# Pieces of the first expert around the third search, half of the third tile's logits, and the order of the row halves

**Profile.** The page is one execution under the profiler, slowest core; times in us unless marked ns, Lnnn a source line. Parts: engine busy times, 40 slices in busy tenths (PEclk is TensorE's granted clock), DMA queues, the critical chain, the costliest instruction groups (busy, mean ns, idle before and its releaser), DMA issues.

```text
span 310.9 us, 6807 instructions
## 1 busy us (share of the span) xinstructions
PE 292.0 (94%) x2149; PEld 252.9 (81%) x2151; DVE 229.5 (74%) x801; ACT 153.4 (49%) x282; POOL 194.7 (63%) x246
## 2 busy tenths in 40 slices
PE   8999998999999999999997779999999999998990
PEld 3999897999999999999872239898989888888990
DVE  0669999888878888888877877767676767338450
ACT  1357646355555555554554225363636353577720
POOL 8200334467878787787733445768787878859831
PEclk9999999999999999999999999999999999999997
DMA  7995002971000000001101321554656565624110
GB/s 256 353 375 197 3 0 79 382 250 35 36 34 34 34 34 34 34 34 67 38 34 70 136 67 36 174 167 179 198 181 198 190 196 177 209 62 143 53 65 19
DMA packets 21769, 37.79 MB, mean 122 GB/s; under 512 B 2416, under 2 KB 14960, under 8 KB 21360
## 3 DMA queue, kind: packets, MB, share of 16 engines
q1 hardware_dynamic: 19184, 31.16, 28.9%
q0 software_dynamic: 2560, 6.31, 6.6%
HBM read 31.17 MB, written 6.29 MB: 120 GB/s over the span
## 4 chain that ended last, share of the span: by engine, by line
PE 78%; DVE 10%; POOL 5%; issue 3%; ACT 2%; ACTq 0%; POOLq 0%; DVEq 0%
PE pair L1178 68%; PE pair L1254 4%; PE pair L1228 2%; DVE cmpb L994 2%; POOL w1p L508 2%; POOL out_dram L529 2%; PE pair L1266 1%; PE pair L1422 1%; DVE sm L851 1%; DVE wneg L765 1%; DVE pair L1028 1%; POOL G L498 1%; DVE ok L1011 1%; POOL pr L278 0%; POOL yT L514 0%
## 5 line engine op out<-in xcount | busy, mean ns | idle before, releaser
L1178 PE MATMUL pair<-yT,w1p 128*128 128x256 f32 x384 | 54.0, 290 | 0.3 <-POOL yT L514 0.3
L1178 PE MATMUL pair<-Bm,pT 128*128 (+1 forms) x384 | 50.4, 287 | 0.2 <-ACT pT L603 0.2
L1178 PEld LDWEIGHTS pair<-yT,w1p 128*128 128x128 f32 x384 | 48.4, 190 | 1.2 <-POOL yT L514 0.5
L1178 PE MATMUL pair<-Am,xTp 128*128 (+1 forms) x192 | 48.3, 400 | 0.0
L1178 PEld LDWEIGHTS pair<-Bm,pT 128*128 128x128 f32 x384 | 47.1, 191 | 0.4 <-issue 0.4
L1178 PE MATMUL pair<-w2s,hT 128*128 128x256 f32 x192 | 47.1, 389 | 0.0
L278 POOL TENSOR_TENSOR pr<-pr,rs 128x1024 f32<-128x1024 f32 (+1 forms) x16 | 31.3, 1954 | 24.4 <-DVE rs L858 15.3
L508 POOL TENSOR_TENSOR w1p<-w1s,w1p 128x512 fp32r<-128x512 f32 x32 | 40.0, 1273 | 5.4 <-ACT w1p L669 5.3
L1178 PEld LDWEIGHTS pair<-Am,xTp 128*128 128x128 f32 x192 | 34.9, 188 | 7.0
L1178 PEld LDWEIGHTS pair<-w2s,hT 128*128 128x128 f32 x192 | 33.8, 190 | 4.3
L714 ACT ACTIVATE hT<-pair,b1s 128x256 f32<-128x256 f32 x48 | 20.2, 471 | 33.8 <-PE pair L1178 33.8
(11 more groups left out here) (153 smaller groups left out, 573.5 us busy)
## 6 DMA issues: line engine op xcount, KB each, us to landing
w1s<-w_dram SPq DMA_DIRECT2D x8, 1024.0 KB, 5.3
w2s<-w_dram SPq DMA_DIRECT2D x8, 1024.0 KB, 5.9
rows_scratch<-row SPq DMA_DIRECT2D x16, 256.0 KB, 2.0
xs<-x_dram SPq DMA_DIRECT2D x1, 2048.0 KB, 17.2
xTs<-xT_dram SPq DMA_DIRECT2D x1, 2048.0 KB, 18.9
wk_s<-wk_dram SPq DMA_DIRECT2D x1, 1024.0 KB, 5.3
wv_s<-wv_dram SPq DMA_DIRECT2D x1, 1024.0 KB, 7.5
wqT_s<-wqT_dram SPq DMA_DIRECT2D x2, 512.0 KB, 9.0
```

The source lines that it names most:

```text
L1178: return nc.tensor.matmul(out_, l, r, start=start, stop=stop)
```

**Old kernel.**

| what | before |
|---|---|
| time, median of 3 runs | 313.43 us (312.89 to 315.13) |
| time of the profiled execution | 312.71 us |
| its span | 310.9 us |
| TensorE busy (matmuls) | 292.0 us, 94% |
| VectorE busy | 229.5 us, 74% |
| GpSimd busy | 194.7 us, 63% |
| ScalarE busy | 153.4 us, 49% |
| share of TensorE in the chain that ended last | 78% |
| share of VectorE in it | 10% |

**Reference program.**

```python
# x: (2, 1024, 256), ctx: (2, 64, 256), 16 heads of 64; 8 experts, F = 1024
q = layernorm(x) @ Wq / 8;  k = ctx @ Wk;  v = ctx @ Wv
attn = einsum('bqhd,bkhd->bhqk', q, k)
attn = softmax(einsum('bhqk,hi->biqk', attn, Wth1))
attn = einsum('bhqk,hi->biqk', attn, Wth2)
x = x + einsum('bqhd,hdc->bqc', einsum('bhqk,bkhd->bqhd', attn, v), Wo)

feat = layernorm(x).reshape(2048, 256)
scores = layer_norm(feat, g, b) @ centroids.T
for e in range(8):                      # each expert takes the 256 best of the tokens left
    s = where(taken, -inf, scores[:, e])
    _, idx = top_k(s, 256);  taken[idx] = True
    rows = feat[idx]
    h = gelu(layer_norm(rows, g, b) @ w1[e] + b1[e]) @ w2[e] + b2[e]
    out[idx] = rows + h
x = x + out
```

**Patch.** Half of the third tile's logits (`logits(s, ..., 0)` at step 2) stands ahead of the transposes of the first tile's probabilities. The statistics of the second half of the tokens' rows and their variances go from the preparation into steps 2, 3 and 4 of VectorE's attention pipeline, and their square roots on GpSimd from step 0 to step 5; the loop starts at step 7 instead of 5. ScalarE makes both rounded halves of an expert's rows first and the full copies after them. For the first expert, the rounded products of piece 0 come ahead of the second search's last totals, those of piece 2 and the rests of both behind them, then piece 1, the spreading of the scores and piece 3; half of the rows' rest is made by VectorE instead of GpSimd. Its later pieces and its `down` pieces are spread anew over the third search, and one `up` piece of the second expert comes ahead of the third search's ranks instead of behind them. Fillers (`keep_busy`) at rounds 6 and 7 of the second search go from three to one and to none.

```diff
@@ -191,6 +191,7 @@
         e_w1h, e_w1l = sem("w1_high"), sem("w1_rest")
         e_w2 = [sem("w2_even"), sem("w2_odd")]
         e_g = [sem(f"gathered{i}") for i in range(GB * ST)]
+        e_yD = sem("first_rows_rest_dve")
         e_gT, e_yT, e_yl, e_h, e_hs = sem("rows_transposed"), sem("rowsT_copied"), sem("rowsT_rest"), sem("hidden_in_psum"), sem("hidden_made")
         e_w2h, e_hh, e_pin, e_pout = sem("w2_high"), sem("hidden_high"), sem("w2_in_psum"), sem("part_split")
         e_o, e_rb, e_fin = sem("expert_out"), sem("residual_bias"), sem("rows_final")
@@ -248,7 +249,7 @@
         def par(t, u, lag):
             return (u - lag) % 2
 
-        A_FIRST, A_LOOP, A_LOOP_END, A_LAST = -1, 5, 15, T + 4
+        A_FIRST, A_LOOP, A_LOOP_END, A_LAST = -1, 7, 15, T + 4
 
         DRAIN = T
         SLOTS = E + 3
@@ -453,8 +454,8 @@
                     nc.gpsimd.tensor_tensor(xTp[:, 1, v, :].rearrange("p (c n) -> p c n", c=CC), xTs[:, :, ds(t * P, P)],
                                             xTp[:, 0, v, :].bitcast(f32).rearrange("p (c n) -> p c n", c=CC),
                                             ALU.subtract).then_inc(s_xTs, 1)
-                if isinstance(s, int) and s in (-1, 0):
-                    x_root(s + 1)
+                if isinstance(s, int) and s in (-1, 5):
+                    x_root(0 if s < 0 else 1)
                 t = s - 1
                 if live(t):
                     v = par(t, u, 1)
@@ -509,8 +510,8 @@
                                         ALU.subtract).then_inc(e_w1l, 1)
 
             def y_rest(e, v):
-                for c in range(CC):
-                    pool.wait_ge(e_yT, 4 * e + 2 * c + 2)
+                for c in range(CC if e > 0 else 1):
+                    pool.wait_ge(e_yT, 4 * e + CC + c + 1)
                     nc.gpsimd.tensor_tensor(yT[:, 1, v, c, :], yF[:, c, :], yT[:, 0, v, c, :].bitcast(f32),
                                             ALU.subtract).then_inc(e_yl, 1)
 
@@ -627,7 +628,7 @@
                     x_high(t, par(t, u, -1))
                 t = s - 1
                 if live(t):
-                    if isinstance(s, int) and s in (1, 4):
+                    if isinstance(s, int) and s in (1, 6):
                         act.wait_ge(s_r1, 1 if s == 1 else 2)
                     exponential(t, par(t, u, 1))
                 t = s - 2
@@ -672,12 +673,14 @@
 
                 act.wait_ge(e_gT, ST * (e + 1))
                 if e > 0:
-                    act.wait_ge(e_yl, CC * e)
+                    act.wait_ge(e_yD, 1)
+                    act.wait_ge(e_yl, CC * e - 1)
                 if e >= 2:
                     act.wait_ge(e_h, FC // 2 * (e - 1))
-                for c in range(CC):
-                    for to in (yF[:, c, :], yT[:, 0, v, c, :]):
-                        nc.scalar.activation(to, bank[0][:, c * CAP:(c + 1) * CAP], ACT.Identity,
+
+                for to in (yT[:, 0, v], yF):
+                    for c in range(CC):
+                        nc.scalar.activation(to[:, c, :], bank[0][:, c * CAP:(c + 1) * CAP], ACT.Identity,
                                              scale=gbs[:, 0, c:c + 1], bias=gbs[:, 1, c:c + 1]).then_inc(e_yT, 1)
 
             def part_free(i):
@@ -807,9 +810,6 @@
                     x_stats((f - 21) // 2)
                 if f == MIXED - 1:
                     x_variance(0)
-                if MIXED <= f < MIXED + T // 2:
-                    x_stats(T // 2 + f - MIXED)
-            x_variance(1)
 
             def x1_add(t, v):
 
@@ -906,6 +906,12 @@
                                             ALU.subtract).then_inc(s_sub, 1)
                 for f in late(s):
                     mixed_rest(f)
+                if isinstance(s, int):
+
+                    for n in {2: (8, 9), 3: (10, 11, 12), 4: (13, 14, 15)}.get(s, ()):
+                        x_stats(n)
+                    if s == 4:
+                        x_variance(1)
                 if isinstance(s, int) and s == 1:
                     dve.wait_ge(s_in["small"], 64)
                     for c in range(CC):
@@ -1116,6 +1122,14 @@
                 nc.vector.tensor_copy(hp[:, 0, q], src).then_inc(e_hh, 1)
                 dve.wait_ge(e_hh, FC // 2 * (e - PARTED) + g + 1)
                 nc.vector.tensor_tensor(hp[:, 1, q], src, hp[:, 0, q].bitcast(f32), ALU.subtract).then_inc(e_pout, 1)
+
+            def first_rows_rest():
+
+
+                c = CC - 1
+                dve.wait_ge(e_yT, CC + c + 1)
+                nc.vector.tensor_tensor(yT[:, 1, 0, c, :], yF[:, c, :], yT[:, 0, 0, c, :].bitcast(f32),
+                                        ALU.subtract).then_inc(e_yD, 1)
 
             def lists(u):
 
@@ -1156,6 +1170,8 @@
                         final(k - 2, 0)
                     if counted:
                         narrow(k, r)
+                if u == 0:
+                    first_rows_rest()
                 if searches(k):
                     select(k)
                 if u == E - 2:
@@ -1290,7 +1306,22 @@
                     last = mm(attn_bank(t)[:, 0:C], pT[:, 1, v, g * P:(g + 1) * P], factor(t, 0, g), False, g == KG - 1)
                 last.then_inc(s_pv, 1)
 
+            def logits(t, v, g):
+
+                for c in range(CC):
+                    last = mm3(bank[2 * v + g][:], lambda i: xTp[:, i, v, c * P:(c + 1) * P],
+                               lambda i: Am[:, i, ds(t // (T // B), 1), c, g * 512:(g + 1) * 512].rearrange(
+                                   "p b n -> p (b n)"), c == 0, c == CC - 1)
+                if g == 1:
+                    last.then_inc(s_lg, 1)
+
             def attn(s, u):
+                ahead = isinstance(s, int) and s == 2
+                if ahead:
+
+                    pe.wait_ge(s_xTs, s + 1)
+                    pe.wait_ge(s_sub, s - 1)
+                    logits(s, par(s, u, 0), 0)
                 t = s - 2
                 if live(t):
                     v = par(t, u, 2)
@@ -1309,12 +1340,8 @@
                         wait_copied(pe, FILLS - 1)
                     wait(pe, s_xTs, t + 1)
                     wait(pe, s_sub, t - 1)
-                    for g in range(2):
-                        for c in range(CC):
-                            last = mm3(bank[2 * v + g][:], lambda i: xTp[:, i, v, c * P:(c + 1) * P],
-                                       lambda i: Am[:, i, ds(t // (T // B), 1), c, g * 512:(g + 1) * 512].rearrange(
-                                           "p b n -> p (b n)"), c == 0, c == CC - 1)
-                    last.then_inc(s_lg, 1)
+                    for g in range(1 if ahead else 0, 2):
+                        logits(t, v, g)
                 for f in late(s):
                     mixed_fill(f)
                 t = s - 3
@@ -1423,31 +1450,51 @@
                                                G[:, b, a, c * P:(c + 1) * P], ident)
                 last.then_inc(e_gT, 1)
 
-            def up(e, f):
-
-                v, g, q = e % 2, f // 2, f % 2
-                if f == 0:
-                    pe.wait_ge(e_w1l, W1_PARTS * (e + 1))
-                if q == 0:
+            def up_bank(f):
+                return bank[1 + f // 2 % 2][:, f % 2 * CAP:(f % 2 + 1) * CAP]
+
+            def up_free(e, f):
+
+                g = f // 2
+                if f % 2 == 0:
                     if g >= 2:
                         pe.wait_ge(e_hs, FC * e + 2 * (g - 1))
                     elif e > 0:
                         pe.wait_ge(e_hs, FC * (e - 1) + 2 * (g + 3))
-                to = bank[1 + g % 2][:, q * CAP:(q + 1) * CAP]
+
+            def up_rounded(e, f):
+
+
                 if f == 0:
-
-                    for c in range(CC):
-                        pe.wait_ge(e_yT, 4 * e + 2 * c + 2)
-                        for i in range(2):
-                            mm(to, w1p[:, i, v, c, 0:P], yT[:, 0, v, c, :], c == 0 and i == 0, False)
-                    for c in range(CC):
-                        pe.wait_ge(e_yl, CC * e + c + 1)
-                        mm(to, w1p[:, 0, v, c, 0:P], yT[:, 1, v, c, :], False, c == CC - 1)
+                    pe.wait_ge(e_w1l, W1_PARTS * (e + 1))
+                up_free(e, f)
+                v, q = e % 2, slice(f * P, (f + 1) * P)
+                for c in range(CC):
+                    pe.wait_ge(e_yT, 4 * e + c + 1)
+                    for i in range(2):
+                        mm(up_bank(f), w1p[:, i, v, c, q], yT[:, 0, v, c, :], c == 0 and i == 0, False)
+
+            def up_rest(e, f):
+
+                v, q = e % 2, slice(f * P, (f + 1) * P)
+                for c in range(CC):
+                    if e == 0 and c == CC - 1:
+                        pe.wait_ge(e_yD, 1)
+                    else:
+                        pe.wait_ge(e_yl, CC * e + c + (1 if e == 0 else 0))
+                    mm(up_bank(f), w1p[:, 0, v, c, q], yT[:, 1, v, c, :], False, c == CC - 1)
+
+            def up(e, f):
+
+                if f == 0:
+                    up_rounded(e, f)
+                    up_rest(e, f)
```

(40 more changed lines are left out.)

**Predicted.** TensorE was taken to bound the attention tiles and the third search. Gains of 0.8 us and 0.4 us sum to 1.2 us, so 313.43 us becomes 312.2 us, range 310.8 to 313.9 us.

**Effect.** About level: a run takes 0.48% less time than it did.

| what | before | after |
|---|---|---|
| time, median | 313.43 us (312.89 to 315.45, 13 runs) | 312.16 us (311.61 to 312.71, 13 runs) |
| time of the profiled execution | 312.71 us | 312.29 us |
| its span | 310.9 us | 310.5 us |
| TensorE busy | 292.0 us | 291.8 us |
| share of TensorE in the chain that ended last | 78% | 72% |

The ratio is 0.9952, with a 95% interval from 0.9934 to 0.997: 0.9 to 2.1 us less. The two profiled executions lie only 0.42 us apart: that of before is 0.72 us under its median and faster than all 13 of its timed runs, that of after is 0.13 us above its median.

The account below looks back on a forecast made before the run.

Parts of the forecast that it names:

- 0.8 us in the attention: Attention tiles: half of the third tile's logits, run in TensorE's 0.91 us wait, brings 0.8 us to the attention's end.
- 0.4 us in the third search: Third search: about 0.85 us of work leaves, less 0.15, 0.2 and 0.1 us, so 0.4 us is gained.
- TensorE bounds the tiles: Attention tiles: TensorE works without a gap except 0.91 us before the first transposes of probabilities, and stays the limit.
- the logits need nothing from the factor it waited for: Third tile: half of its logits, about 1.5 us of a 3.01 us group, needs nothing from VectorE's mixed factor.
- the 0.6 us that I expected: Attention: the first transposes of probabilities come about 0.6 us later, the rest of the logits ends about 0.9 us earlier.
- the statistics would be just absorbed by VectorE: Three attention tiles: the last gets about 2 us extra against 0.95 us idle; probabilities had about 2 us to spare.
- VectorE was ahead in the preparation: Preparation: eight statistics of 0.42 us and an aggregate of 0.63 us leave a stretch where VectorE was ahead anyway.
- VectorE's split of the rows: Ahead of the selection: VectorE splits half of the rows, for which 0.15 us was subtracted.
- The piece that leaves: Third search on TensorE: three first-expert pieces instead of two now lie in front, so about 0.85 us of work leaves.
- The wait for the lists: Third search: lists waiting on GpSimd, for which 0.2 us was subtracted.
- The wait at its end: End of the third search: waiting, for which 0.1 us was subtracted.
- Later searches keep their period and pass the gain on: Searches after the third: their period stays the same and the gain reaches the end, with no loss subtracted.

**Why the prediction was right, and where a step missed.**

I predicted 312.2 us (310.8 to 313.9) from 0.8 us in the attention and 0.4 us in the third search. The kernel takes 312.16 us. That the sum came out is luck: the attention gave more than I counted, the third search less, and a loss behind it that I had put at nothing took the surplus away.

The main cause of the measured outcome is half of the third tile's logits in TensorE's idle time before the first transposes of probabilities. With it, alone or in the changed kernel, the stretch from the last factor matmuls to the first attention product takes 7.91 us; without it 9.02 to 9.04 us. That is 1.13 us, and it is still there behind the tiles: with these logits alone moved, it is 139.68 us from the last factor matmuls to the spreading of scores that opens the third search, against 140.84 us before, and 264.1 us to the last recorded instruction against 265.2 us. Taken out of the changed kernel, the time rose to 313.44 us, which can't be told from the 313.74 us of the kernel before on that chip.

- That TensorE bounds the tiles, and that the logits need nothing from the factor it waited for: right. The tiles stay 7.14 us apart and the gain passes through them.
- The size, 0.8 us: too small. I took the idle time of 0.91 us from the trace and counted a little less. That idle time is counted from the end that the trace shows for the last matmul. From start to start, the last 16 factor matmuls and the gap took 4.53 us (45.70 to 50.23). With the logits behind them the same 16 took 3.27 us (46.00 to 49.27). So the gap was worth 1.26 us (4.53 less 3.27), of which cutting the logits in two cost about 0.1 us; and the transposes came 0.31 us later instead of the 0.6 us that I expected. The Trainium skill's page "Perfetto Trace Analysis", section "Tensor Engine Instruction (MATMUL, LD_WEIGHTS)", says that a matmul's reported end is an estimate; the trace agrees, as the 16 are shown with 3.62 us while the next matmul starts 3.27 us after the first of them.
- That the statistics would be just absorbed by VectorE: right, and more than that. The tiles keep 7.14 us each, with 0.88 us to spare in the tile that took the most. Moved alone they gave 313.50 us against 313.09 us, and put back into the changed kernel they gave 312.06 us: no gain in either. That VectorE was ahead in the preparation, as I wrote, does not show as idle time there, since it worked without a gap; it shows in that time taken off it changed nothing.
- That the third search would gain a net 0.4 us: somewhat too much. It is 0.35 us shorter, and the way there from the first attention product is 0.05 us longer (I had subtracted 0.15 us for VectorE's split of the rows on that way). The piece that leaves takes 0.80 us, near the 0.85 us that I counted. The wait for the lists that I had priced at 0.2 us is there (0.19 us more from the first total to the second, 2.53 us against 2.34 us). The wait at its end, priced at 0.1 us, is 0.28 us.
- "Later searches keep their period and pass the gain on": this is the step that missed. The fifth and sixth keep 15.30 us, but the fourth is 0.21 us longer, and the list of the seventh expert's tokens (the matmuls that collect the chosen tokens) comes 0.23 us later behind that search's ranks (the matmuls that number them).
  - The fourth search has two parts. The first, 0.10 us, is in all four kernels with the moved pieces, with either order of the row halves: the first matmul behind the spreading of scores starts 0.25 to 0.26 us after it instead of 0.16 us. There the spreading comes behind the wait for VectorE's selection, which the kernel before does not have at this place, so this belongs to the third search's price; that the wait is the reason is not shown by a run of its own. The other 0.11 us is in the changed kernel's trace alone, where the transposes of the second half of the third expert's gathered rows start 0.17 us after the total ahead of them (0.04 us before); its cause was not found.
  - The list is late because of the row order. I had not counted what rounding the halves first does to the experts behind the first one: GpSimd's rest of their rows waits for the full copies, which now come last. It waits 0.97 us once instead of 0.51 and 0.19 us, and its program order holds the list back. With the old order for those experts the stretch from the ranks to the list went from 3.98 us back to 3.75 us. The Trainium skill's page "PSUM — Partial Sum Buffer", section "Engine vs sequencer instructions", says that GpSimd's queue is strictly first in, first out; the trace agrees, as the list starts 0.02 us after the scatter ahead of it, whose own work is for an older expert.

Up to the seventh expert's list the trace has gained 0.99 us: 1.13 + 0.35 - 0.05 - 0.21 - 0.23. So the moved pieces of the first expert are worth about nothing in this trace: 0.35 us won, 0.49 us given back. No run has them alone; with the statistics, and without the logits, they gave the 313.44 us above. Behind the list, 0.3 us more is missing in three of the traces at the last two activations; it is absent in the changed kernel with its statistics put back, though that code is the same, and it stays unexplained. From the last factor matmuls to the last recorded instruction the changed kernel's profiled execution gains 0.7 us (264.5 against 265.2 us), and the medians lie 1.27 us apart. The difference comes with the kernel before, whose profiled execution was 0.72 us faster than its median; what its usual executions lose, no trace shows.

**What to carry to other kernels.**

Price an idle time on TensorE from start to start of the matmuls around it; a piece that needs nothing from what TensorE waits for was worth nearly that whole length here (1.13 of 1.26 us), because TensorE was the limit behind it. When an order is changed for the sake of one use, look at every later use of the same helper: here the order meant for the first expert made an in-order engine start later for the others, and at one place TensorE paid 0.23 us for it. And take work off an engine that looks full only where a wait ends on it: VectorE worked without a gap through the second half of the preparation, yet the idle time of 1.43 us that it had there once the statistics were moved away changed nothing that could be measured.

**What was not expected of the hardware.**

Sixteen matmuls shown with 3.62 us let the next one start after 3.27 us. Single waits without a cause in the profile came up in some traces and not in others: 0.47 us on VectorE behind a conversion in one trace, where the kernel before goes on 0.11 us after the same conversion, and 0.3 us on ScalarE before its last two activations in three. They are as large as the terms argued about. And the spread of one kernel is not a constant: the kernel before went 2.6 us over its lowest time in two sets of runs and 1.8 us in a third.
